# The layer norm ahead of attention done in transposed form on GpSimd, with its statistics spread through DRAM

**Profiler page.** The page is one execution under the profiler, slowest core; times in us unless marked ns, Lnnn a source line. Parts: engine busy times, 40 slices in busy tenths (PEclk is TensorE's granted clock), DMA queues, the critical chain, the costliest instruction groups (busy, mean ns, idle before and its releaser), DMA issues.

```text
span 353.1 us, 8612 instructions
## 1 busy us (share of the span) xinstructions
PE 320.1 (91%) x2873; PEld 191.9 (54%) x2873; DVE 273.1 (77%) x458; ACT 221.9 (63%) x434; POOL 184.6 (52%) x296
## 2 busy tenths in 40 slices
PE   2855799999999999999999999999979999999995
PEld 2731344454545444445455454445558888888883
DVE  3879889989889998998999999874364676677452
ACT  3350477878778778787787778867424555454442
POOL 4677476775775865967989967511201133023100
PEclk9985699999999999999999999999989999999999
DMA  6964054423424424424324233000000000000000
GB/s 182 301 139 110 23 172 100 117 58 96 115 56 103 105 51 111 104 51 114 97 59 116 70 81 86 8 9 2 0 3 30 0 30 30 30 0 30 30 31 30
DMA packets 39676, 25.43 MB, mean 72 GB/s; under 512 B 4048, under 2 KB 39264, under 8 KB 39520
## 3 DMA queue, kind: packets, MB, share of 16 engines
q1 hardware_dynamic: 39200, 24.80, 27.1%
q10 hardware_dynamic: 448, 0.27, 0.4%
HBM read 5.12 MB, written 2.11 MB: 20 GB/s over the span
## 4 chain that ended last, share of the span: by engine, by line
PE 81%; ACT 7%; DVE 5%; DMA 3%; issue 2%; POOL 0%; ACTq 0%; SPq 0%; DVEq 0%
PE OT L1142 18%; PE S L1108 14%; PE S L1261 9%; PE S L1262 8%; PE P L1070 4%; PE S L1096 3%; PE P L1175 3%; PE P L1159 3%; DVE NMAX L819 3%; ACT OTS L620 3%; PE P L1271 2%; PE P L1083 2%; PE P L1272 2%; ACT HT L588 2%; PE S L1251 2%
## 5 line engine op out<-in xcount | busy, mean ns | idle before, releaser
L819 DVE TENSOR_REDUCE NMAX<-S 128x4 f32<-128x1024 f32 x128 | 154.0, 1218 | 17.6 <-PE S L1096 16.2
L615 ACT ACTIVATE PT<-S 128x512 f32<-128x512 f32 x256 | 139.0, 598 | 23.0 <-PE S L1108 21.2
L1096 PE MATMUL S<-ST 64*128 64x256 bf16 x512 | 84.2, 284 | 7.1 <-DVE NMAX L819 6.4
L1108 PE MATMUL S<-ST 64*128 64x256 bf16 x512 | 84.6, 275 | 4.1 <-ACT PT L615 2.0
L1142 PE MATMUL OT<-PT,VS 128*32 128x256 f32 x1024 | 68.5, 385 | 0.2 <-ACT PT L615 0.2
L918 DVE SCALAR_TENSOR_TENSOR LO<-S,HI 128x512 fp32r<-128x512 f32 x64 | 41.8, 687 | 34.7 <-ACT HI L671 33.8
L1108 PEld LDWEIGHTS S<-ST 64*128 64x128 bf16 x512 | 33.0, 94 | 45.8 <-ACT PT L615 30.5
L671 ACT ACTIVATE HI<-S 128x512 fp32r<-128x512 f32 x56 | 30.7, 604 | 34.4 <-PE S L1262 32.5
L1261 PE MATMUL S<-HI,W 128*128 128x512 f32 x128 | 52.1, 407 | 0.0
L1262 PE MATMUL S<-LO,W 128*128 128x512 f32 x128 | 50.7, 396 | 0.0
L494 POOL TENSOR_TENSOR FHLO<-FH,FHHI 128x512 fp32r<-128x512 f32 x8 | 10.3, 1288 | 67.6 <-DVE FHHI L905 67.6
(11 more groups left out here) (128 smaller groups left out, 456.4 us busy)
## 6 DMA issues: line engine op xcount, KB each, us to landing
ST<-QKP SPq DMA_DIRECT2D x94, 128.0 KB, 2.5
SWAPPED<-TURNED SPq DMA_DIRECT2D x52, 64.0 KB, 2.0
out<-OUT SPq DMA_DIRECT2D x8, 256.0 KB, 2.1
X<-in_x SPq DMA_DIRECT2D x1, 1024.0 KB, 8.4
ST<-MROW SPq DMA_DIRECT2D x16, 64.0 KB, 2.0
GA<-gate_rows SPq DMA_DIRECT2D x1, 1024.0 KB, 4.9
ST<-NOROW SPq DMA_DIRECT2D x12, 64.0 KB, 2.1
ROPE<-in_rope SPq DMA_DIRECT2D x1, 512.0 KB, 5.3
```

What stands on the lines that cost most here:

```text
L615: act.activation(PT[:, h % (2 * QUAD), :, :], S2[h % 2][:, :, :], ACT.Exp).then_inc(exp_ready, 1)
L819: dve.tensor_reduce(NMAX[:, b.pair, :, :, j].rearrange("p t a -> p a t"), S1[j % 2][:, :, :, :], AX.X, ALU.max, negate=True).then_inc(max_ ...
L1096: ins = pe.matmul(S1[j % 2][:, a, t, :], rows[:, 0, t * LANES:(t + 1) * LANES], rows[:, 1, :], start=True, stop=True)
L1108: ins = pe.matmul(S2[h % 2][:, t, :], rows[:, 1, t * LANES:(t + 1) * LANES], rows[:, 0, :], start=True, stop=True)
```

**Timings so far.**

| | us |
|---|---|
| median of 3 runs | 357.64 |
| the profiled execution | 354.95 |
| its span in the trace | 353.1 |
| one batch in the middle (start of the gated weights to the next, 133.60 to 146.99) | 13.4 |
| TensorE, VectorE, ScalarE, GpSimd busy in 133.6 to 147.0 | 12.95, 12.14, 10.52, 9.34 |
| longest idle time of GpSimd in a batch, before the split of the maxima | 3.53 to 3.60 |
| SyncE's issues in a batch: x6 stack parts, x1 clearing, x4 exchanges, x1 maxima | 4.80, 0.54, 2.58, 0.57 |

**Task.**

```python
mod = (_silu(c) @ wmod).reshape(16, 6, 1, 128)
sa, ca, ga, sb, cb, gb = (mod[:, n] for n in range(6))   # ga, gb kept at least 0.25 from zero
h = _layernorm(x, axis=-1) * (1 + ca) + sa
x = x + ga * attention(h)        # rotary q, k; softmax(q k^T / sqrt(8)) v; w_o
h = _layernorm(x, axis=-1) * (1 + cb) + sb
x = x + gb * ffn(h)              # three dense layers of signs, 256-512-512-128
```

**Modification.** The host hands in x a second time, as x_t with features on partitions. For batches 4 to 15 (the 5th to the 16th) VectorE still takes mean and variance of each token, and GpSimd makes the reciprocal deviation in place beside the mean. SyncE stores these rows to DRAM (4-byte pieces, since tokens lie on partitions), reads them back to all 128 partitions, and loads the transposed x. GpSimd subtracts and multiplies in transposed form into XN, after the split of the maxima and before the rotation; ScalarE modulates XN at step 6 in place of the PSUM bank at step 7. TensorE's transposes of these batches are gone, and project_qk has taken over their wait for the bank. SyncE's loop is written out for 16 iterations.

```diff
-PE_AT = dict(qk=0, values=(3, 5, 7), last_values=1, turn_y=2, turn_y_back=3, v=4, turn_max=5, out=6, turn_x=7, gates=3)
-ACT_AT = dict(copy_ot=1, copy_yt=3, copy_v=4, copy_mt=5, modulate=7)
+PE_AT = dict(qk=0, values=(3, 5, 7), last_values=1, turn_y=2, turn_y_back=3, v=4, turn_max=5, out=6, gates=3)
+ACT_AT = dict(copy_ot=1, copy_yt=3, copy_v=4, copy_mt=5, modulate=6)
...
+            def load_turned(b):
+
+                wait(sp, xhat_ready, b.count(1, 1 - RING))
+                sp.dma_start(XT[b.slot][:, :, :], x_t[b.known]).then_inc(xt_loaded[b.slot], 16)
+
+            def store_rows(b):
+
+                sp.wait_ge(rows_ready, b.known - FIRST_X + 1)
+                sp.dma_start(ln_rows[b.pair].rearrange("t n p -> p t n"), MEANVAR[:, b.pair, :, :],
+                             allow_slow_non_contiguous=True).then_inc(rows_stored, 16)
+
+            def spread_rows(b):
+
+                sp.wait_ge(rows_stored, 16 * (b.known - FIRST_X + 1))
+                sp.dma_start(LNB[:, :, :, :].rearrange("p t n q -> p (t n q)"),
+                             ln_rows[b.pair].rearrange("t n q -> (t n q)").unsqueeze(0).to_broadcast(
+                                 [EMB, TILES * 2 * LANES])).then_inc(rows_loaded, 16)
+
...
             def iteration(b):
-                prep, following = b.plus(3), b.plus(1)
+                prep, following, ahead, later = b.plus(3), b.plus(1), b.plus(4), b.plus(5)
+                if prep.exists() and prep.known >= RING:
+                    clear_max_rows(prep)
+                if ahead.exists():
+                    store_rows(ahead)
                 if prep.exists():
-                    if b.known is None or prep.known >= RING:
-                        clear_max_rows(prep)
                     swap(prep)
+                if ahead.exists():
+                    spread_rows(ahead)
+                if later.exists():
+                    load_turned(later)
...
-            def normalise(b):
+            def normalising_rows(b):
 
                 wait(pool, stats_ready, b.count(1, 1))
-                wait(pool, xhat_ready, b.count(1, 0))
                 mv = MEANVAR[:, b.pair]
                 pool.tensor_tensor(VAR[:, b.pair, :], mv[:, :, 1], CONST[:, 1, 0:TILES], ALU.add).then_inc(ln_step, 1)
-                xs = X[:, b.known, :, :] if b.known is not None else X[:, bass.ds(b.number(), 1), :, :].rearrange("p o t e -> p (o t) e")
-                pool.tensor_tensor(CENTRED[:, :, :], xs, mv[:, :, 0].unsqueeze(2).to_broadcast([LANES, TILES, EMB]),
-                                   ALU.subtract).then_inc(ln_step, 1)
-                wait(pool, ln_step, b.count(3, 1 - 3 * FIRST_X))
-                pool.tensor_tensor(SCALER[:, :], VAR[:, b.pair, :], CONST[:, 0, 0:TILES], ALU.pow).then_inc(ln_step, 1)
-                wait(pool, ln_step, b.count(3, 3 - 3 * FIRST_X))
-                wait(pool, xT_ready, b.count(1, 0))
-                pool.tensor_tensor(XH[:, :, :], CENTRED[:, :, :], SCALER[:, :].unsqueeze(2).to_broadcast([LANES, TILES, EMB]),
-                                   ALU.mult).then_inc(xhat_ready, 1)
+                wait(pool, ln_step, b.count(1, 1 - FIRST_X))
+                pool.tensor_tensor(mv[:, :, 1], VAR[:, b.pair, :], CONST[:, 0, 0:TILES], ALU.pow).then_inc(rows_ready, 1)
+
+            def normalise_turned(b):
+
+                wait(pool, rows_loaded, b.count(16, 16 - 16 * FIRST_X))
+                wait(pool, xt_loaded[b.slot], b.in_slot(16) - 16)
+                pool.tensor_tensor(CENT[:, :, :], XT[b.slot][:, :, :], LNB[:, :, 0, :], ALU.subtract).then_inc(centred, 1)
+                wait(pool, centred, b.count(1, 1 - FIRST_X))
+                wait(pool, hT_ready, b.count(1, 0))
+                pool.tensor_tensor(XN[:, :, :], CENT[:, :, :], LNB[:, :, 1, :], ALU.mult).then_inc(xhat_ready, 1)
...
                 if ahead.exists():
-                    normalise(ahead)
+                    normalising_rows(ahead)
...
                 if following.exists():
                     split_max(following)
+                if ahead.exists():
+                    normalise_turned(ahead)
...
             def modulate(b):
 
-                wait(act, xT_ready, b.count(1, 1))
+                if b.known is not None and b.known < FIRST_X:
+                    wait(act, xT_ready, b.count(1, 1))
+                    normed = P[:, 0:SEQ]
+                else:
+                    wait(act, xhat_ready, b.count(1, 1))
+                    wait(act, v_ready, b.count(1, 0))
+                    normed = XN[:, :, :].rearrange("p t q -> p (t q)")
...
             def project_qk(b):
 
                 wait(pe, hT_ready, b.count(1, 1))
+                wait(pe, x1_ready, b.count(1, -4))
...
-                    if ahead.exists() and s == PE_AT["turn_x"]:
-                        turn_x(ahead)
...
+        "x_t": a["L0_attn_x"].reshape(BATCHES, LANES, TILES, EMB).transpose(0, 3, 2, 1),
```

More of the change, by code:

```diff
@@ L83, in wait, with adaln_block @@
         engine.wait_ge(sem, value)
-def adaln_block(nc: bass.Bass, x, wq, wk, wv, wo, rope, eye, pick, c_t, wmod, k0, k1, k2, scales, gate_rows, out):
+def adaln_block(nc: bass.Bass, x, wq, wk, wv, wo, rope, eye, pick, c_t, wmod, k0, k1, k2, scales, x_t, gate_rows, ln_rows, out):
     f32, f32r, bf16, u8 = mybir.dt.float32, mybir.dt.float32r, mybir.dt.bfloat16, mybir.dt.uint8
@@ L127, in adaln_block @@
         ONE = sb("ONE", [LANES, 2])
-        SCALER = sb("SCALER", [LANES, TILES])
-        CENTRED = sb("CENTRED", [LANES, TILES, EMB])
         XH = sb("XH", [LANES, TILES, EMB])
+        XT = [sb(f"XT{r}", [EMB, TILES, LANES]) for r in range(RING)]
+        LNB = sb("LNB", [EMB, TILES, 2, LANES])
+        CENT = sb("CENT", [EMB, TILES, LANES])
+        XN = sb("XN", [EMB, TILES, LANES])
         HT = sb("HT", [EMB, SEQ])
@@ L199, in adaln_block @@
         swapped = sem("swapped")
+        xt_loaded = [sem(f"xt_loaded{r}") for r in range(RING)]
+        rows_ready, rows_stored, rows_loaded, centred = sem("rows_ready"), sem("rows_stored"), sem("rows_loaded"), sem("centred")
         q_ready, k_ready, v_ready, v_copied = sem("q_ready"), sem("k_ready"), sem("v_ready"), sem("v_copied")
@@ L343, in _ @@
                 whole_stack(Batch(0, n))
+            load_turned(Batch(0, FIRST_X))
             max_rows(Batch(0, 0))
             sp.wait_ge(norow_set, 1)
[L346 to L350, removed]
+            for b in range(BATCHES):
                 iteration(Batch(0, b))
@@ L583, in modulate @@
             def modulate(b):
-                wait(act, xT_ready, b.count(1, 1))
+                if b.known is not None and b.known < FIRST_X:
[5 more added lines that the diff above has]
+                    normed = XN[:, :, :].rearrange("p t q -> p (t q)")
                 if b.known == 0:
                     act.wait_ge(mod_step, 2)
-                act.activation(HT[:, :], P[:, 0:SEQ], ACT.Identity, bias=col(MOD, 0, b),
+                act.activation(HT[:, :], normed, ACT.Identity, bias=col(MOD, 0, b),
                                scale=col(MOD, 1, b)).then_inc(hT_ready, 1)
@@ L1046, in turn_x @@
                 wait(pe, xhat_ready, b.count(1, 1))
[L1047 to L1052, removed]
+                wait(pe, hT_ready, b.known)
                 for t in range(TILES):
@@ L1416 @@
     gate_rows = nc.dram_tensor("gate_rows", (BATCHES, EMB), mybir.dt.float32, kind="Internal").ap()
-    adaln_block(nc, *args, gate_rows, out)
+    ln_rows = nc.dram_tensor("ln_rows", (2, TILES, 2, LANES), mybir.dt.float32, kind="Internal").ap()
+    adaln_block(nc, *args, gate_rows, ln_rows, out)
     r = _run(nc, [{f"in_{k}": v for k, v in arrays.items()}], core_ids=[0])
```

**Effect.** Change in run time: +34.0%.

The changed kernel takes 477.21 us (median of 4 runs, 476.4 to 479.63) against 357.25 us of the kernel before in the same runs (4 runs, 354.84 to 358.28): ratio 1.340, 95% interval 1.335 to 1.345. It is slower, as predicted, but by 120 us where 30 were forecast; the range ended at 404 us.

The account below looks back on a forecast made before the run. GpSimd's in-order loop through the DRAM trip was to bound the kernel, about 3 us over the 13.4 us batch. A loss of 12 x 2.7 - 2 = about 30 us, with no gain seen, gave 387 us, range 372 to 404.

Parts of the forecast that it names:

- Direction: Whole kernel: slower by over 0.5%, chance 0.91; faster by over 0.5% 0.06, within 0.5% 0.03.
- first mechanism: GpSimd's in-order queue: normalising waits for the DRAM trip before rotate-and-split, a loop about 3 us longer than 13.4 us.
- the store's landing: SyncE's store of the rows: landing needs about as long as issuing the four exchanges behind it, 2.57 us.
- the 3.7 of the forecast: SyncE, store's start to spread's start: from near R+2.3 to near R+6, R being the end of a rotate-and-split.
- 3 were put down: Spread copy of 256 KB: starts near R+6, lands some 2.5 to 3.5 us later, at R+9.
- the predicted sum: GpSimd's loop from R: store R+2.3, spread R+6, landed R+9, normalised R+10.3, next rotate-and-split ends near R+16.4.
- the term for the 4-byte store: SyncE's store of the rows: 0.6 to 1.2 us of issue, landing within about the exchanges' 2.57 us.
- Its last line: Total loss over twelve iterations, the first 2 us or so absorbed: 12 x 2.7 - 2 = about 30 us.
- The gain: TensorE loses two transposes (0.44 us): at most about 0.5 us a batch, 12 x 0.5 = 6 us, none seen.

**Why the prediction was wrong in size.**

**Direction and first mechanism: right.** The prediction said that the trip of mean and deviation through DRAM would close a loop in GpSimd's in-order queue, longer than the 13.4 us of a batch, and that every batch would then wait. So it was: a batch takes 23.6 us after the change, made of 2.0 us to the store's issue, 8.7 to the issue of the spread, 5.3 to the subtraction, 1.5 of normalising and 6.1 of rotation and split. GpSimd waited 119.8 us for the spread rows.

**The step that failed: the store's landing.** The prediction let the store of the rows land while the four exchanges were being issued, about 2.6 us after its own issue. It took 8.1 us from the end of its issue, and the spread of the rows, which waits for that landing, was issued 8.7 us after the store in place of the 3.7 of the forecast: 5.0 of the 7.2 us by which the batch came out longer (23.6 against 16.4). Another 2.3 us stood in the spread itself, 5.3 us to the subtraction where 3 were put down. With the same bytes stored in 16-byte pieces (128 in place of 512 pieces of 4 bytes), and nothing else changed in what is computed, the kernel took 399.5 us in place of 477.2, and one batch 16.6 us. That batch follows the predicted sum almost term by term: 2.0, 3.3, 3.5, 1.8 and 6.1 us against 2.3, 3.7, 3, 1.3 and 6.1, together 16.4; the store's landing there was 1.7 us after its issue (median), and the spread's term fell to 3.5. With it the kernel lies inside the predicted range of 372 to 404 us, so the term for the 4-byte store is what the forecast had wrong. (Its last line also took 2.7 us a batch where its own terms give 16.4 - 13.4 = 3.0; that is 4 us in all and changes nothing.) The warning stood in the diff: the call carries a flag for slow non-contiguous transfers, and the prediction priced it as issue time alone.

The Trainium skill, DMA: Bandwidth & Descriptors, Rules for kernel authors, says that a strided last dimension lowers to one descriptor an element. The pages of the profile agree: packets under 512 B number 10,768 after the change and 6,160 with whole pieces, and the difference, 4,608, is 12 x (512 - 128).

**Main cause of the measured outcome: 512 four-byte pieces a batch in the queue that everything else uses.** They cost 477.2 - 399.5 = 77.7 us of the 120. They act in two ways: the spread waits for them, and what is issued right behind them lands late. The second way was not in the prediction at all, and it is shown by itself. The kernel before the change with only this store added, read by nobody, took 421.9 us against 355.8, because the exchanges of q and k issued right behind it let GpSimd start its rotation only 10.3 us after the store's issue began. And when the changed kernel worked with the rows of earlier batches, so that nobody waited for a fresh trip, it still took 423.8 us. No run separates the number of the pieces from their size, or issues the store from another engine's queue, so which of these makes it slow is open.

The same page of the Trainium skill, section Two DMAs through the same engine are not ordered, says that descriptors within one queue of a DMA engine start in order. The late exchanges fit this: in the kernel with only the store added they landed 7.0 us after the last of them was issued, where the median without it is 2.0 us.

**The rest: the trip inside the loop, even at its proper length.** With whole pieces, letting the kernel work with the rows of earlier batches, so that nobody waits for a fresh trip, brought it from 399.5 to 360.8 us, 38.7 us. This is the part that the prediction had priced, at 30 us. The split depends on the order, as both costs share the same waits: taking the waits away first gives 53.4 us (477.2 to 423.8), and the whole pieces after that 63.0.

**The gain: right that it is unseen.** The prediction put it at 0.5 us a batch and saw nothing of it. With both costs removed three undisturbed batches took 13.0 us each in place of 13.4, but the kernel stayed 1.2% above the one before (interval 0.7 to 1.6%). Two batches in which GpSimd also prepares signs and weights lost 0.7 and 1.8 us there, and three early ones 0.6 us each, with the rotation waiting 0.35 to 0.64 us for the exchanges. What remains of about 5 us is open in its parts.

**TensorE's clock is no cause.** Its granted clock was 0.969 in the profiled execution before and 0.836 after. In the middle it was 1.00 in one batch before and 0.72 to 0.79 in four batches after, an average of stretches at 2.4 and at 1.2 GHz, with TensorE busy for 14.2 to 16.6 of 23.3 to 23.6 us. But no term of the loop that sets the 23.6 us is TensorE's, and without the small pieces and the waits the clock stood at 1.00 in the middle again.

**What to carry to other kernels.**

Count the pieces of a DMA, not only its bytes: 2 KB in 512 pieces of 4 bytes took 8.1 us to land, 128 KB in long ones 2.5, and it pays to store rows in the order in which they lie and to let the reader stride (0.87 in place of 0.72 us here). Price such a DMA twice, once for whoever waits for it and once for what is issued right behind it. And draw the loop: a result fetched in the middle of an engine's in-order list, from data made at the start of the same pass, adds its whole latency less the idle time to every pass.

**What was not expected.**

In the kernels with the 4-byte store, engines that wait for none of the new DMAs sometimes stop together for about 3 us, and the profile names as releaser only "remote". From the waits of the kernel after (us in total, times, longest):

```profile
DVE NMAX L853 <- remote: 21.6, 8, 3.7
```

Here is one such stop, from its timeline. ScalarE, whose input TensorE had made at 210.48, goes on at 213.67, and the spread, which waits for the store's landing, is issued at 214.01:

```profile
210.48 0.29 PE L1154 MATMUL P<-EYEB,NPART 128*128 128x128 bf16 x2
...
213.67 0.38 ACT L666 ACTIVATE MROW<-P 128x256 bf16<-128x256 bf16 x1 [3.31 <-remote]
213.84 1.23 DVE L853 TENSOR_REDUCE NMAX<-S 128x4 f32<-128x1024 f32 x1 [2.60 <-remote]
214.01 0.33 SPq L337 DMA_DIRECT2D LNB<-ln_rows  x1
```

The waits of the kernel before, and of the two kernels with whole pieces, name no such releaser. What the engines lack in that time was not tried. The stop lies inside the 8.7 us between the store and the spread. In four batches in the middle it ends at 167.31, 191.33, 213.67 and 237.98, within 0.9 us of the spread's issue at 167.39, 190.52, 214.01 and 238.32, and from 210 to 214 the profile shows no busy DMA engine either. So the late landing and the stop may be one thing: that the small store causes the delay is shown, but not whether its pieces travel for 8.1 us or something holds up the engines and the landing together.
